# Attention with unnormalised probabilities: the inverse sums are stored and applied to the output in the finish stage

## The chip, the core and the metric

The kernel runs on one core of a Trainium2 chip. The metric is device time in microseconds (us), of one launch, all stages included. The engines are TensorE (PE in the rows, its weight loads PEld), VectorE (DVE), ScalarE (ACT), GpSimd (POOL) and SyncE (SP), which here only issues DMAs.

## What is computed

The input x is 64 sequences of 32 tokens of width 512. First comes attention over a paged cache, whose result is added to x; three linear layers with LoRA adapters (one adapter per sequence), each added to x, follow. Cut to the attention:

```python
q = rope(rmsnorm(x @ Wq.T))          # 32 heads of 128
k, v = rope(rmsnorm(x @ Wk.T)), x @ Wv.T    # 8 heads of 128
k_all = concat(k_cache[block_table], k)     # 512 cached + 32 new keys
v_all = concat(v_cache[block_table], v)
scores = q @ k_all * SCALE, masked beyond cache_seqlens
probs = softmax(scores, axis=-1)
o = probs @ v_all
x = x + o @ Wo.T
x = x + L1(x);  x = x + L2(x);  x = x + L3(x)
```

Softmax is exp(score - max) divided by its sum over the 544 keys. The division is by one number per query row, so it may be done on the probabilities or on the output o.

## The kernel before

Three functions run one after the other, each in a block of its own that all engines enter and leave together: `project` (q, k and v, to scratch in DRAM), `attend`, and `finish` (the output projection and the three layers). The change touches the last two.

**attend.** One unit is one key head of one sequence: 128 query rows (4 query heads of 32 tokens) against 544 keys; there are 64 x 8 = 512 units. Every engine runs the same loop over units, written out for 16 (two sequences, PAIR) inside a hardware loop, and each takes a unit at its own lag. For unit u:
- ScalarE rounds keys and queries (`split_high`, L686), VectorE takes the remainder (`split_low`, L748), PE makes scores of six matmuls (L805 to L807) into PSUM.
- VectorE adds the mask and finds the largest (`mask_scores`, L758); ScalarE takes the exponential and the sum of it in one go (L695), into `probs` and `sums`.
- VectorE inverts the sum (L767), scales the 512 cached columns of `probs` in place (L772), and the 32 new ones into `probs_new` (L777). `probs_scaled` counts these for PE.
- PE turns `probs` (four transposes, L821; the new keys of four heads together, L828), ScalarE copies them out (L702, L708), PE multiplies by V (L846, L858) into PSUM as D x rows, ScalarE copies `oT` (L716) and SP stores it to `scratch["o"]` (L593).

V's rows are gathered on GpSimd's queue (L668): per sequence it waits until the last gather has landed, prepares indices (L649), the mask (L655) and the new rows (L664), and issues four gathers of 512 KB. Keys and queries come on SP's queue, sixteen pages of 128 KB and more per sequence.

**finish.** 16 tiles of 128 tokens (four sequences). A tile's output projection runs in 8 chunks of 4 heads. SP loads a chunk of o into `o_raw` (two buffers; 128 partitions x 4 sequences x 512 B, L1014) once the chunk two earlier is split; ScalarE rounds it (`oh`, L1073), VectorE takes the remainder (`ol`, L1127), PE runs 12 matmuls (L1195). Between chunks of tile t stand steps of tile t-1 (`chain`): transposes of x, the adapter's hidden values, base weights, and sums into x (L1156, behind chunks 1, 4 and 6); behind chunk 7 the projection's sum (L1176). In VectorE's order the split of chunk c+1 comes ahead of the chain step of slot c.

Wo and the base weights come as 40 pieces of 256 KB through the ring `stage` of STAGES buffers: load (L1010), rounding (L1095), remainder (L1163). Pieces 0 to 31 go in the first tile, four per chunk. Pieces 32 to 35 are loaded at the end of tile 0 and split at the start of tile 1; pieces 36 to 39 are loaded at its chunk 1 and split at its chunk 2. SP waits ahead of piece p for `w_lo_ready` of p - STAGES + 1:

```python
for p in loads_of(t, c):
    wait(sp, w_lo_ready, p - STAGES + 1)
```

## Time and profile before

| | us |
|---|---|
| median of 3 runs (2550.3 to 2555.38) | 2550.86 |
| the profiled execution | 2541.39 |
| its span, first to last instruction | 2539.4 |
| project | 0 to about 670 |
| attend | about 673 to 1939 |
| finish, first tile | about 1940 to 1990 |
| finish, the rest | 1990 to 2539 |

The page gives PE 95% busy, VectorE 72%, ScalarE 65%, GpSimd 54%. PE's busy time is of matmuls in a pipeline, so it says that PE had work, not that it ran at its peak. The chain of work that ended last is followed back from the last instruction; a row of it names an engine and line, or a DMA. The granted TensorE clock of the span is 0.987 of 2.4 GHz.

### The profile page before, as it was taken

The numbers are of one execution on the slowest core, as the hardware profiler recorded it, in microseconds if no ns is written. First come the engines' busy times: TensorE is split into PE (matmuls) and PEld (weight loads), VectorE is DVE, ScalarE is ACT, GpSimd is POOL, SyncE is SP. The second block draws the span as 40 slices with busy tenths as digits, with TensorE's granted clock in tenths as the row PEclk, the third lists the DMA queues.
The fourth block names the chain that finished last, engine by engine and source line by source line (L and its number), as shares of the span: only waits on it lengthen the run. The fifth ranks groups of instructions, "written<-read, shape, count | busy, mean of one in ns | idle before, by whom it ended". The sixth has DMA issues, their size and how long they took to land. (4 is left out here: it accounts for less than half of the span.)

```text
span 2539.4 us, 56665 instructions
## 1 busy us (share of the span) xinstructions
PE 2409.6 (95%) x15904; PEld 2126.6 (84%) x15904; DVE 1839.6 (72%) x3953; ACT 1645.6 (65%) x4298; POOL 1378.9 (54%) x1482
## 2 busy tenths in 40 slices
PE   8999999999499999999999999999997999999998
PEld 7777777777399999999999999999996677777776
DVE  4499999999488888989899989989886422222222
ACT  4466666666487888888888888988886422222221
POOL 0399999999434445444444444444443444444443
PEclk9999999999799999999999999999998999999999
DMA  5233333333688887788888888887885533323331
GB/s 190 99 96 96 96 109 96 95 96 95 229 290 296 281 299 267 265 300 284 273 294 287 286 276 279 306 274 268 299 286 180 172 94 99 101 90 103 96 97 61
DMA packets 418708, 495.40 MB, mean 195 GB/s; under 512 B 35986, under 2 KB 339138, under 8 KB 416068
## 3 DMA queue, kind: packets, MB, share of 16 engines
q1 hardware_dynamic: 372868, 347.19, 42.2%
q0 software_dynamic: 45760, 147.31, 16.7%
q8 instruction: 29, 0.48, 0.1%
q14 instruction: 51, 0.42, 0.1%
HBM read 290.94 MB, written 88.08 MB: 149 GB/s over the span
## 5 line engine op out<-in xcount | busy, mean ns | idle before, releaser
L846 PE MATMUL banks<-a_probsT,a_v 128*128 128x128 f32 x4096 | 545.6, 276 | 32.8 <-DMA a_v<-in_v_rows,a_vrow_now 29.2
L846 PEld LDWEIGHTS banks<-a_probsT,a_v 128*128 128x128 f32 x4096 | 499.1, 192 | 40.6 <-issue 38.2
L748 DVE TENSOR_TENSOR a_kqlo<-a_kqraw,a_kqhi 128x672 fp32r<-128x672 f32 x512 | 438.3, 856 | 37.2 <-ACT a_kqhi L686 37.0
L758 DVE CUSTOM_DVE_ANT_0 a_scores<-banks,a_mask 128x544 f32<-128x544 f32 x512 | 368.2, 719 | 118.5 <-PE banks L807 97.6
L686 ACT CAST a_kqhi<-a_kqraw 128x672 fp32r<-128x672 f32 x512 | 382.2, 747 | 24.5 <-DMA a_kqraw<-in_k_cacheT 24.5
L702 ACT COPY a_probsT<-banks 128x512 f32<-128x512 f32 x512 | 301.6, 589 | 145.5 <-PE banks L821 144.4
L695 ACT ACTIVATE a_probs<-a_scores,a_nmax 128x544 f32<-128x544 f32 x512 | 387.6, 757 | 6.2 <-DVE a_nmax L758 3.4
L805 PE MATMUL banks<-a_kqhi 128*128 128x272 f32 x1024 | 339.2, 331 | 30.3 <-DVE a_kqlo L748 30.3
L1056 POOL DMA_INDIRECT f_down<-in_down,f_down_now x192 | 216.5, 1128 | 246.2 <-PE banks L1237 200.8
L668 POOL DMA_INDIRECT a_v<-in_v_rows,a_vrow_now x256 | 271.8, 1062 | 113.5 <-issue 61.4
L441 PE MATMUL banks<-p_wh,p_xh 128*128 128x512 f32 x768 | 315.0, 410 | 8.8 <-DVE p_wl L343 7.7
L821 PE MATMUL banks<-a_ident,a_probs 128*128 128x128 f32 x2048 | 308.1, 273 | 13.5 <-ACT a_probsT L702 12.7
L441 PE MATMUL banks<-p_wl,p_xh 128*128 128x512 f32 x768 | 301.4, 392 | 0.0
L441 PE MATMUL banks<-p_wh,p_xl 128*128 128x512 f32 x768 | 300.7, 392 | 0.0
L807 PE MATMUL banks<-a_kqhi,a_kqlo 128*128 128x272 f32 x1024 | 297.1, 290 | 0.0
L806 PE MATMUL banks<-a_kqlo,a_kqhi 128*128 128x272 f32 x1024 | 296.3, 289 | 0.0
L406 DVE TENSOR_TENSOR p_normed<-p_rotated,p_rinv 128x512 f32<-128x512 f32 x160 | 271.6, 1697 | 30.4 <-POOL p_rinv L258 29.0
L649 POOL COPY a_vrow_now<-a_vrow 128x4 int32 (+1 forms) x64 | 20.1, 315 | 501.0 <-DMA a_v<-in_v_rows,a_vrow_now 500.0
L248 POOL TENSOR_TENSOR p_by_sin<-p_proj,p_sin_w 128x512 f32<-128x512 f32 x160 | 220.8, 1380 | 97.7 <-ACT p_proj L309 97.7
L772 DVE TENSOR_SCALAR a_probs<-a_probs,a_rsum 128x512 f32<-128x512 f32 x512 | 261.5, 511 | 0.0
L821 PEld LDWEIGHTS banks<-a_ident,a_probs 128*128 128x128 f32 x2048 | 243.2, 140 | 17.2 <-issue 15.8
L1195 PE MATMUL banks<-f_woh,f_oh 128*128 128x512 f32 x512 | 228.1, 446 | 22.0 <-DVE f_wol L1163 21.4
(125 smaller groups left out, 5020.4 us busy)
## 6 DMA issues: line engine op xcount, KB each, us to landing
a_kqraw<-a_kcache SPq DMA_DIRECT2D x880, 128.0 KB, 5.7
q_scratch<-p_rot_out SPq DMA_DIRECT2D x128, 256.0 KB, 2.3
a_kqraw<-q_scratch SPq DMA_DIRECT2D x64, 512.0 KB, 7.6
o_scratch<-a_oT SPq DMA_DIRECT2D x128, 256.0 KB
f_o_raw<-o_scratch SPq DMA_DIRECT2D x128, 256.0 KB, 2.8
a_kqraw<-in_k_cacheT SPq DMA_DIRECT2D x144, 128.0 KB, 4.9
p_wraw<-in_w_all SPq DMA_DIRECT2D x12, 1024.0 KB, 5.3
v_scratch<-p_vout SPq DMA_DIRECT2D x32, 256.0 KB, 2.0
```

The source lines that it names most:

```text
L441: last = pe.matmul(ps[:, n % 4, :], x_part[:, t // X_TILES, kt, cols], w_part[:, c, kt, :], start=(kt == 0 and x_part is xh and w_part is wh),
L668: pool.indirect_dma_start(v[:, par, j, :], None, a["v_rows"], bass.IndirectOffsetOnAxis(ap=vrow_now[:, par, j:j + 1], axis=0))\
L686: act.copy(kqhi[:, n % RING, :].rearrange("d (j s) -> d j s", s=PSIZE), kqraw[:, par, :, n % HK, :])\
L695: act.activation(probs[:, n % SLOTS, :], scores[:, par, :], ACT.Exp, bias=nmax[:, par:par + 1], scale=-1.0, accum_out=sums[:, n % 4:n % 4 ...
L702: act.copy(probsT[:, par, :, :].rearrange("k j q -> k (j q)"), ps[:, turn_bank(n), :])\
L748: dve.tensor_tensor(kqlo[:, n % RING, :].rearrange("d (j s) -> d j s", s=PSIZE), kqraw[:, par, :, n % HK, :], kqhi[:, n % RING, :].bitcast ...
L758: dve.tensor_tensor_reduce(scores[:, par, :].rearrange("q (a k) -> q a k", a=2), ps[:, 2 * par:2 * par + 2, 0:HALF_KEYS], mask[:, (n // HK ...
L805: pe.matmul(out, kqhi[:, slot, q_cols], kqhi[:, slot, keys], start=True, stop=False)
L806: pe.matmul(out, kqhi[:, slot, q_cols], kqlo[:, slot, keys], start=False, stop=False)
L807: last = pe.matmul(out, kqlo[:, slot, q_cols], kqhi[:, slot, keys], start=False, stop=True)
L821: last = pe.transpose(ps[:, turn_bank(n), P * j:P * j + P], probs[:, n % SLOTS, P * j:P * j + P], ident[:, :])
L846: last = pe.matmul(ps[:, OUT_BANK + half, P * place:P * place + P], v[:, b_par, j, D * (n % HK):D * (n % HK) + D], probsT[:, par, j, :], s ...
```

## The change

In `attend` PE takes the exponentials as they are. VectorE's scaling (L772) and its reciprocal per unit (L767) are gone; the new keys' 32 columns are copied into `probs_new` unscaled. `sums` holds 16 columns, one for each head and sequence of a pair. VectorE inverts 8 of them once per sequence into `rsum`, and once per pair of sequences turns `rsum` in 32x32 blocks into `rsumT`, which SP stores to a new DRAM tensor, `scratch["r"]` (16 KB per pair).

In `finish` SP loads, with each chunk of o, the inverses that belong to it: `r_now`, the same for all 128 partitions (a broadcast read), in pieces of 256 B, 256 KB written in all. VectorE multiplies `o_raw` by them in place, two instructions of 256 columns per chunk, and ScalarE's rounding waits for that (`o_scaled`) instead of the load. `r_now` takes 4 KB per partition; STAGES goes from 5 to 3, which frees as much.

```diff
         probs_new = sb("probs_new", [P, 2, HALF_HEADS, SEQ])
-        sums = sb("sums", [P, 4])
-        rsum = sb("rsum", [P, 4])
+        sums = sb("sums", [P, PAIR])
+        rsum = sb("rsum", [P, SEQ])
+        rsumT = sb("rsumT", [P, SEQ])
...
+            def store_rsum(b):
+
+                sp.wait_ge(rsum_turned, b + 2)
+                sp.dma_start(scratch["r"].rearrange("i p s -> (i p) s")[bass.ds(P // 2 * b, P), :], rsumT[:, :])\
+                  .then_inc(rsum_stored, 16)
...
                 if not is_number(b, 0):
                     store(b - 1)
+                if par == 0 and not is_number(b, 0):
+                    store_rsum(b - 2)
...
             store(BATCH - 1)
+            store_rsum(BATCH - 2)
+            sp.wait_ge(rsum_stored, 16 * BATCH // 2)
             for half in range(HALVES):
                 sp.wait_ge(o_stored[half], 16 * BATCH)
...
                 act.wait_ge(scores_masked, u + 1)
                 wait(act, probs_turned, u - SLOTS + 1)
-                wait(act, new_scaled, u - SLOTS + 1)
-                wait(act, rsum_ready, u - 3)
+                wait(act, new_gathered, u - SLOTS + 1)
+                place = 2 * (n % HK) + n % PAIR // HK
+                if n % HK == 0:
+                    wait(act, rsum_ready, 2 * i + n // HK - 1)
                 act.activation(probs[:, n % SLOTS, :], scores[:, par, :], ACT.Exp, bias=nmax[:, par:par + 1],
-                               scale=-1.0, accum_out=sums[:, n % 4:n % 4 + 1]).then_inc(probs_ready, 1)
+                               scale=-1.0, accum_out=sums[:, place:place + 1]).then_inc(probs_ready, 1)
...
             dve.memset(v[:, :, GATHERS, :], 0.0).then_inc(zeroed, 1)
+            dve.memset(rsum[:, :], 0.0).then_inc(zeroed, 1)
+            dve.wait_ge(zeroed, 2)
...
-            def invert_sum(i, n):
+            def gather_new(i, n):
                 u = PAIR * i + n
                 dve.wait_ge(probs_ready, u + 1)
-                dve.reciprocal(rsum[:, n % 4:n % 4 + 1], sums[:, n % 4:n % 4 + 1]).then_inc(rsum_ready, 1)
-
-            def scale(i, n):
-                u = PAIR * i + n
-                dve.wait_ge(rsum_ready, u + 1)
-                dve.tensor_scalar(probs[:, n % SLOTS, 0:CACHED], probs[:, n % SLOTS, 0:CACHED],
-                                  rsum[:, n % 4:n % 4 + 1], None, ALU.mult).then_inc(probs_scaled, 1)
                 group, place = (PAIR // HALF_HEADS) * i + n // HALF_HEADS, n % HALF_HEADS
                 if place == 0:
                     wait(dve, new_turned, group - 1)
-                dve.tensor_scalar(probs_new[:, (n // HALF_HEADS) % 2, place, :], probs[:, n % SLOTS, CACHED:KEYS],
-                                  rsum[:, n % 4:n % 4 + 1], None, ALU.mult).then_inc(new_scaled, 1)
+                dve.tensor_copy(probs_new[:, (n // HALF_HEADS) % 2, place, :], probs[:, n % SLOTS, CACHED:KEYS])\
+                   .then_inc(new_gathered, 1)
+
+            def invert_sums(i, n):
+
+                seq, cols = 2 * i + n // HK, slice(n // HK, PAIR, 2)
+                wait(dve, rsum_turned, 2 * i)
+                dve.reciprocal(rsum[:, cols], sums[:, cols]).then_inc(rsum_ready, 1)
+                if n == PAIR - 1:
+                    dve.wait_ge(rsum_ready, seq + 1)
+                    wait(dve, rsum_stored, 16 * i)
+                    dve.transpose(rsumT[:, :], rsum[:, :]).then_inc(rsum_turned, 2)
...
             def step(i, n):
-                if there(i, n - 4):
-                    invert_sum(i, n - 4)
                 if there(i, n - 3):
                     mask_scores(i, n - 3)
                 if there(i, n - 4):
-                    scale(i, n - 4)
+                    gather_new(i, n - 4)
+                    if n % HK == HK // 2 - 1:
+                        invert_sums(i - (n < HK // 2), (n - 4) % PAIR)
...
                 u, par = PAIR * i + n, n % 2
-                pe.wait_ge(probs_scaled, u + 1)
+                pe.wait_ge(probs_ready, u + 1)
...
-                    pe.wait_ge(new_scaled, u + 1)
+                    pe.wait_ge(new_gathered, u + 1)
...
         G = BPT * RANK
-        STAGES = 5
+        STAGES = 3
...
         o_raw = sb("o_raw", [P, 2, BPT, QUARTER, SEQ])
+        r_now = sb("r_now", [P, 2, 2, REP, 2 * SEQ])
...
         def _(sp):
+            def load_chunk(t, c):
+
+                sp.dma_start(as_loaded(o_raw, c % 2), o_chunk(t, c)).then_inc(o_loaded[c % 2], 16)
+                r = scratch["r"][bass.ds(2 * t, 2), :, :].rearrange("i (r x) s -> i r x s", r=REP)[:, :, 2 * c:2 * c + 2, :]
+                sp.dma_start(r_now[:, c % 2, :, :, :], r.rearrange("i r e s -> i r (e s)").unsqueeze(0)
+                             .to_broadcast([P, 2, REP, 2 * SEQ]))\
+                  .then_inc(o_loaded[c % 2], 16)
+
             for c in range(2):
-                sp.dma_start(as_loaded(o_raw, c), o_chunk(0, c)).then_inc(o_loaded[c], 16)
+                load_chunk(0, c)
...
                     if not (is_number(t, TILES - 1) and c + 2 >= CHUNKS):
                         sp.wait_ge(o_lo_ready, CHUNKS * t + c + 1)
-                        ahead = (t, c + 2) if c + 2 < CHUNKS else (t + 1, c + 2 - CHUNKS)
-                        sp.dma_start(as_loaded(o_raw, c % 2), o_chunk(*ahead)).then_inc(o_loaded[c % 2], 16)
+                        if c + 2 < CHUNKS:
+                            load_chunk(t, c + 2)
+                        else:
+                            load_chunk(t + 1, c + 2 - CHUNKS)
...
             def split_high(t, c):
                 n, par = CHUNKS * t + c, c % 2
-                act.wait_ge(o_loaded[par], 16 * (CHUNKS // 2 * t + c // 2 + 1))
+                act.wait_ge(o_scaled, 2 * n + 2)
                 wait(act, o_used, n - 1)
...
             def split_low(t, c):
                 n, par = CHUNKS * t + c, c % 2
+                dve.wait_ge(o_loaded[par], 32 * (CHUNKS // 2 * t + c // 2 + 1))
+                for i in range(2):
+                    o_two = o_raw[:, par, 2 * i:2 * i + 2, :, :].rearrange("d e h s -> d h e s")
+                    dve.tensor_tensor(o_two, o_two, r_now[:, par, i, :, :].rearrange("d h (e s) -> d h e s", e=2),
+                                      ALU.mult).then_inc(o_scaled, 1)
                 dve.wait_ge(o_hi_ready, n + 1)
...
+    scratch["r"] = nc.dram_tensor("r_scratch", (BATCH // 2, P, SEQ), F32, kind="Internal").ap()
```

Where the order moves. VectorE in the loop of attend, two units, before (L748 is the split, L758 the mask; `a_` names are attend's buffers):

```order
L767 RECIPROCAL a_rsum<-a_sums 128x1
L758 ISA a_scores,a_nmax<-banks,a_mask 128x544
L758 ISA a_nmax 128x1
L772 TENSOR_SCALAR a_probs<-a_probs,a_rsum 128x512
L777 TENSOR_SCALAR a_probs_new<-a_probs,a_rsum 128x32
L748 TENSOR_TENSOR a_kqlo<-a_kqraw,a_kqhi 128x672
L767 RECIPROCAL a_rsum<-a_sums 128x1
L758 ISA a_scores,a_nmax<-banks,a_mask 128x544
L758 ISA a_nmax 128x1
L772 TENSOR_SCALAR a_probs<-a_probs,a_rsum 128x512
```

VectorE in the same loop after, around the end of a pair of sequences (L786 is the copy of the new columns, L764 the split, L774 the mask):

```order
L786 COPY a_probs_new<-a_probs 128x32
L763 REGISTER_ALU
L764 TENSOR_TENSOR a_kqlo<-a_kqraw,a_kqhi 128x672
L63 REGISTER_ALU
L774 ISA a_scores,a_nmax<-banks,a_mask 128x544
L774 ISA a_nmax 128x1
L786 COPY a_probs_new<-a_probs 128x32
L63 ISA
L793 RECIPROCAL a_rsum<-a_sums 128x8
L795 REGISTER_ALU
L63 REGISTER_ALU
L797 STREAM_TRANSPOSE a_rsumT<-a_rsum 128x32
```

Per unit the reciprocal and the 512-column scaling are gone and the copy of 32 columns stands in the place of the second scaling; a reciprocal of 8 columns and a transpose stand once a pair as shown, and a reciprocal alone once more.

SP at the start of the finish stage, before (`f_stage` is the ring, `f_o_raw` the chunk of o):

```order
L1000 UNCONDITIONAL_BRANCH
L1003 DMA f_o_raw<-o_scratch 128x4x128 x2
L1010 DMA f_stage<-in_woT 128x512 x4
L1014 DMA f_o_raw<-o_scratch 128x4x128
L1010 DMA f_stage<-in_woT 128x512 x4
L1014 DMA f_o_raw<-o_scratch 128x4x128
```

SP at the same place after (L1025 and L1027 are `load_chunk`, `f_r_now` the inverses, L1039 the ring):

```order
L1021 UNCONDITIONAL_BRANCH
L1025 DMA f_o_raw<-o_scratch 128x4x128
L1027 DMA f_r_now<-r_scratch 128x8x64
L1025 DMA f_o_raw<-o_scratch 128x4x128
L1027 DMA f_r_now<-r_scratch 128x8x64
L1039 DMA f_stage<-in_woT 128x512 x4
L1025 DMA f_o_raw<-o_scratch 128x4x128
L1027 DMA f_r_now<-r_scratch 128x8x64
L1039 DMA f_stage<-in_woT 128x512 x4
L1025 DMA f_o_raw<-o_scratch 128x4x128
L1027 DMA f_r_now<-r_scratch 128x8x64
```

A load of `f_r_now` stands behind every load of `f_o_raw`, and two of them ahead of the first weight piece.

VectorE in tile 1 of the finish stage, before (L1176 is the projection's sum of tile 0, L1163 the pieces' remainder, L1127 the chunk's):

```order
L1127 TENSOR_TENSOR f_ol<-f_o_raw,f_oh 128x512
L1176 TENSOR_TENSOR f_x_now<-f_x_in,banks 128x512
L1163 TENSOR_TENSOR f_bwl<-f_stage,f_bwh 128x512 x4
L1127 TENSOR_TENSOR f_ol<-f_o_raw,f_oh 128x512
L1136 TENSOR_TENSOR f_xTl<-banks,f_xTh 128x512
L1127 TENSOR_TENSOR f_ol<-f_o_raw,f_oh 128x512
L1144 SCALAR_TENSOR_TENSOR f_hidden<-banks,f_own 64x128
L1156 TENSOR_TENSOR f_x_now<-f_x_now,banks 128x512
L1163 TENSOR_TENSOR f_bwl<-f_stage,f_bwh 128x512 x4
```

VectorE in tile 1 after (L1160 are the multiplies, L1163 the chunk's remainder, L1199 the pieces'):

```order
L1160 TENSOR_TENSOR f_o_raw<-f_o_raw,f_r_now 128x4x2x32 x2
L1163 TENSOR_TENSOR f_ol<-f_o_raw,f_oh 128x512
L1212 TENSOR_TENSOR f_x_now<-f_x_in,banks 128x512
L1199 TENSOR_TENSOR f_bwl<-f_stage,f_bwh 128x512 x4
L1160 TENSOR_TENSOR f_o_raw<-f_o_raw,f_r_now 128x4x2x32 x2
L1163 TENSOR_TENSOR f_ol<-f_o_raw,f_oh 128x512
L1172 TENSOR_TENSOR f_xTl<-banks,f_xTh 128x512
L1160 TENSOR_TENSOR f_o_raw<-f_o_raw,f_r_now 128x4x2x32 x2
L1163 TENSOR_TENSOR f_ol<-f_o_raw,f_oh 128x512
L1180 SCALAR_TENSOR_TENSOR f_hidden<-banks,f_own 64x128
L1192 TENSOR_TENSOR f_x_now<-f_x_now,banks 128x512
L1199 TENSOR_TENSOR f_bwl<-f_stage,f_bwh 128x512 x4
```

The multiplies (L1160) stand ahead of each chunk's remainder and behind the sum of the slot before (L1212 and L1192 are the sums now); the four base pieces stand behind the sum as they did.

## Rows read from the trace of the kernel before

**Rows 1.** four stretches: length; busy PE, PEld, DVE, ACT, POOL; PEclk, DMA share, GB/s
```profile
673.00:1940.00 1267.00, 1216.44 (x10368) 1204.20 (x10368) 1109.86 (x3072) 1086.19 (x2302) 577.12 (x691) 0.99 0.83 281
1940.00:1948.00 8.00, 0.00 (x0) 0.00 (x0) 1.24 (x2) 1.75 (x3) 3.76 (x7) 0.50 0.85 253
1948.00:1990.00 42.00, 31.99 (x100) 21.77 (x101) 29.34 (x49) 25.32 (x43) 20.83 (x19) 0.83 0.85 275
1990.00:2540.00 550.00, 540.12 (x2493) 415.30 (x2492) 156.13 (x270) 133.03 (x251) 248.69 (x253) 1.00 0.31 94
```

**Rows 2.** PE waits in attention, by releaser: us in total, times, longest
```profile
PE banks L846 <- DMA a_v<-in_v_rows,a_vrow_now: 29.2, 26, 2.1
PE banks L821 <- ACT a_probsT L702: 12.7, 14, 3.0
...
PE banks L821 <- DVE a_probs L772: 0.5, 1, 0.5
```

**Rows 3.** PE's timeline in attention, one group of four heads: start us, us
```profile
1399.99 0.38 PE L805 MATMUL banks<-a_kqhi 128*128 128x272 f32 x1
...
1409.33 0.38 PE L805 MATMUL banks<-a_kqhi 128*128 128x272 f32 x1
```

**Rows 4.** VectorE's groups in attention: busy us, mean ns, idle before
```profile
L772 DVE TENSOR_SCALAR a_probs<-a_probs,a_rsum 128x512 f32<-128x512 f32 x512 | 261.5, 511 | 0.0
...
L767 DVE RECIPROCAL a_rsum<-a_sums 128x1 f32<-128x1 f32 x512 | 79.6, 155 | 15.0 <-ACT a_probs L695 10.5
```

**Rows 5.** GpSimd's timeline over one gather of V
```profile
1414.95 0.19 POOL L649 COPY a_vrow_now<-a_vrow 128x4 int32 x1 [7.08 <-DMA a_v<-in_v_rows,a_vrow_now]
...
1434.68 0.22 POOL L649 COPY a_vrow_now<-a_vrow 128x4 int32 x1 [8.13 <-DMA a_v<-in_v_rows,a_vrow_now]
```

**Rows 6.** the gather instruction's line: duration ns min/median/max
```profile
L668 POOL DMA_INDIRECT a_v<-in_v_rows,a_vrow_now x256: 933/982/1648, 658.6 to 1913.0; - x128
```

**Rows 7.** the chain that ended last, finish stage: start us, us, what
```profile
1940.87 5.92 DMA f_stage<-in_woT
...
1976.79 6.22 DMA f_stage<-in_woT
...
2268.39 5.49 PE banks L1195 x24
...
2303.48 5.49 PE banks L1195 x24
```

**Rows 8.** the weight pieces' stage buffers, first tile: min/median/max ns
```profile
L1010 SPq DMA_DIRECT2D f_stage<-in_woT x32: 327/379/1263, 1940.9 to 1978.4; - x32
L1095 ACT CAST f_woh<-f_stage x32: 618/620/627, 1946.8 to 1984.9; 128x512 fp32r<-128x512 f32 x32
...
  PE banks L1195: 21.4, 10
...
DMA to landing us min/median/max: 2.7/4.2/6.8
```

**Rows 9.** SyncE's queue, 1000:1900 and 1990:2500: packets, MB, share of 16 engines
```profile
q1 hardware_dynamic: 145057, 157.64, 51.9%
...
q1 hardware_dynamic: 66067, 39.03, 25.3%
```

**Rows 10.** DMA issues of the page: count, KB, median us to landing
```profile
f_o_raw<-o_scratch SPq DMA_DIRECT2D x128, 256.0 KB, 2.8
```

**Rows 11.** VectorE's timeline in the finish stage, behind layer 2's sum
```profile
2268.49 0.69 DVE L1156 TENSOR_TENSOR f_x_now<-f_x_now,banks 128x512 f32<-128x512 f32 x1 [3.59 <-PE banks L1237]
2269.10 0.68 DVE L1127 TENSOR_TENSOR f_ol<-f_o_raw,f_oh 128x512 fp32r<-128x512 f32 x1
```

**Rows 12.** PE's timeline in the finish stage: first tile, and a steady one
```profile
1948.86 0.63 PE L1195 MATMUL banks<-f_woh,f_ol 128*128 128x512 f32 x1
...
1952.27 0.55 PE L1195 MATMUL banks<-f_woh,f_oh 128*128 128x512 f32 x1
...
2270.99 0.39 PE L1195 MATMUL banks<-f_woh,f_oh 128*128 128x512 f32 x1
```

More of the change, by code:

```diff
@@ L476, in attend @@
         OUT_BANK = 6
+        PAIR = 2 * HK
         def turn_bank(n, new=False):
@@ L535, in attend @@
         rsum_ready = sem("rsum_ready")
-        probs_scaled = sem("probs_scaled")
-        new_scaled = sem("new_scaled")
+        rsum_turned = sem("rsum_turned")
+        rsum_stored = sem("rsum_stored")
+        new_gathered = sem("new_gathered")
         oT_ready = sem("oT_ready")
-        PAIR = 2 * HK
         UNITS = BATCH * HK
@@ L935, in finish @@
         o_loaded = [sem("o_loaded0"), sem("o_loaded1")]
+        o_scaled = sem("o_scaled")
         o_hi_ready = sem("o_hi_ready")
```

## The prediction

> **What bounds the kernel now.** First read the stretches [rows 1]. TensorE (PE) is busy for 1216.4 of the 1267 us of attention, and for 540.1 of 550 us once the first tile of the finish stage is over. In between stand 8 us with no matmul, and 42 us of which PE fills 32. So PE sets the time nearly everywhere, except in the 50 us in which the finish stage fills up.
>
> The waits of PE in attention come next [rows 2]: 29.2 us for gathered V, 12.7 us for ScalarE's copy of the turned probabilities, and 0.5 us, once, for VectorE's scaled probabilities. That last row is the one the change removes. PE's timeline [rows 3] gives the floor: one group of four heads starts at 1399.99 and the next at 1409.33, 9.34 us with no wait inside, so 128 groups take 1195.5 us of the 1267. At most some 70 us are to be had in attention by anything that leaves PE's work as it is.
>
> In the finish stage the chain of waits [rows 7] shows what paces the first tile: loads of weight pieces, 5.92 us for the first and up to 6.22 later. A piece lands (median 4.2 us), ScalarE rounds it (0.62), VectorE takes the rest (0.68, [rows 11] for that shape), and only then is its stage buffer free for the next load. PE waits 21.4 us for these pieces [rows 8].
>
> **Part by part: attention.** VectorE loses the scaling (512 times 511 ns) and the single reciprocals (512 times 155 ns) [rows 4]: 261.5 + 79.6 = 341 us of its time. It gets back 64 reciprocals of 8 columns and 32 small transposes, about 10 us at the 155 ns of a one-column reciprocal each. The copy of the new keys' 32 columns remains. None of it is on PE's path, by [rows 2]: the work that covers it is PE's own 9.34 us per group. Direct gain: 0.5 us. ScalarE's wait on the inverses is of a sequence two earlier, long done. The store of the inverses is issued 32 times on SP's queue, behind the output stores, and its data are ready before those; some 0.4 us each (a weight load takes 0.38 us to issue, [rows 8]), in slack. Only the last one shows: it follows the last output store, and its landing holds the end of the stage by about 0.4 us.
>
> There is an indirect gain. GpSimd's gather of V is a chain of its own [rows 5]: from 1414.95 to 1434.68 it goes through its copies, the mask, four gathers, and 8.13 us of landing, 19.7 us per sequence, as long as PE's. A gather instruction takes 933 ns at best and up to 1648, median 982, so something stretches it at times [rows 6]. If VectorE's scaling is part of that, the four gathers and four copies get some 0.5 us shorter per sequence and part of the 29.2 us goes. I take a gain of 8 us. Ends: 0, if landing alone sets it, and 42, all waits of [rows 2].
>
> The Trainium skill, "SBUF — State Buffer", Who interferes with whom, says that tensor_scalar can run in a mode in which VectorE takes the port pair it shares with GpSimd, and whoever comes second stands still. By the spread in [rows 6] the trace agrees that something blocks now and then; the rule would make the gain the larger end rather than nothing.
>
> **Start of the finish stage.** Two broadcast loads of inverses now go ahead of the first weight pieces. Each writes 128 x 2 KB in pieces of 256 B: 1024 packets and 16 for the semaphore. Their price is bounded by SP's queue [rows 9]. In attention 145057 packets took 51.9% of 16 engines over 900 us, 51.5 ns each at a mean of 1087 B; in the finish stage 66067 took 25.3% over 510 us, 31.2 ns each at 591 B. The line through both gives 17.5 ns at 256 B: 1040 x 17.5 / 16 = 1.14 us per load. If small packets cost what 591 B do, it is 2.0 us. Two loads ahead of the first piece (which lands 5.92 us after issue, [rows 7]) cost 2 us, as the fourth and fifth piece no longer share the queue. Ends 0 and 5.
>
> **First tile.** The ring of stage buffers shrinks from 5 to 3. Now 32 pieces are rounded from 1946.8 to 1985.5, 1.21 us each [rows 8], so a buffer turns over in 5 x 1.21 = 6.0 us: 4.2 landing, 0.62, 0.68, and 0.5 of issue and turn. With 3 in flight less is queued, but an inverse load stands ahead of every fourth piece: I take a landing of 3.6, turnover 5.5, 1.84 us a piece, 58.9 us for 32. That is **+20 us**. Ends: landing 2.8 (the least is 2.7), 50 us, +11; landing 4.2 + 1.1, 75 us, +37. PE's own 12 matmuls per four pieces need only 12 x 0.43 = 5.1 us even at the low clock, so they hide.
>
> **Two late pieces.** Piece 35 now waits on SP until VectorE has finished piece 32, and that stands in VectorE's order behind the first tile's last sum. So SP is held, with the next chunk's load behind it. From that sum: 0.69 for piece 32, 0.5 issue, 3.6 landing, 0.62, 0.69, then two multiplies 0.7, cast 0.62, rest 0.69: 8.1 us until chunk 1 is ready. PE meanwhile has chunk 0 (12 matmuls, half of a piece of 5.49 us in [rows 7]) and a transpose, some 3 us: **+5 us**. Piece 39 waits likewise for piece 36 in tile 1, behind a layer's sum: +5.5. Ends for both 6 and 14. After such a gap PE runs at 1.2 GHz for a while: the granted clock was 0.50 in the idle 8 us and 0.83 in the 42 us behind it [rows 1], and eight matmuls took from 1948.86 to 1952.27 there, 0.43 us each instead of 0.23 (5.49 us for 24) [rows 7, 12]: 1.7 us; two gaps, +3.5.
>
> **Steady tiles.** Each chunk gets two multiplies of 256 columns, 0.34 us each from the 0.6 us between starts behind a 512-column one [rows 11]. Mostly they lie beside PE. One place does not hide them: behind a layer's sum. Now the sum starts at 2268.49 and the rest of the next tile's first chunk at 2269.10, its cast long done [rows 11]; PE begins that chunk after chunk 7, at 2270.99 [rows 12]. With the change the multiplies, then the cast (0.62), then the rest (0.69) follow from 2269.10: 2269.10 + 0.7 + 0.1 + 0.62 + 0.05 + 0.69 + 0.1 = 2271.35, late by 0.36 us. At the sums of layers 0 and 1 and of the projection PE has a transpose (0.36 us) more to do, and it comes out even. With a restart I take 0.6 us a tile, 14 tiles: **+8 us**. Ends 0 and 25. The loads: 1.14 us per chunk of 4.39 us (a tile takes 35.1 us, [rows 7]) adds 26% to a DMA share of 0.31 [rows 1]. An output load lands in 2.8 us [rows 10], the inverses behind it in about 3.9; loop of a buffer 0.1 + 3.9 + 2.2 = 6.2 us for two chunks, of which the tightest pair lasts 5.5 us plus a 0.36 us transpose, others 7 and more. Even.
>
> The Trainium skill, "DMA: Bandwidth & Descriptors", Specifications, says that below 512 B the DMA engines read, modify and write, and lose their rate. No row here has data packets that small. By that rule at twice the 31 ns the sum would be the second rival's.
>
> **Sum.** −8 −0.5 +0.4 +2 +20 +10.5 +3.5 +8 = **+36 us**. The profiled execution took 2541.4 us, so 2577; it lies 9.5 us under the median of the runs, 2550.9, which is what is predicted: **2587 us**.
>
> **Rivals.**
> *Attention pays for it (faster).* If VectorE's scaling is what makes V late, all 42 us of waits in [rows 2] go. With the low ends elsewhere (+0.4 + 0 + 11 + 6 + 2 + 0 = 19) this gives −23: 2528. It decides the sign from a gain of 20 us in attention. For it: V's chain is as long as PE's. Against: in [rows 5] 8.13 us of the period is landing, which VectorE does not touch. 8%.
> *Small packets or one hot row (much slower).* All 128 partitions read the same 2 KB of r_scratch. At 62 ns a packet a load takes 4.0 us; with the 0.31 x 4.39 = 1.4 us there is now, 5.4 us a chunk against PE's 4.39: the finish stage is bound by DMA, +1.0 x 120 = +120, and the first tile +25 more: 2730. 12%.
> *Packets at the 591 B price (somewhat slower).* 2.0 us a load, landing 4.8, loop 7.1 us against 5.9 in the tightest pair: 1.2 us a tile, +17, and +8 in the first tile: 2612. 17%.
> *No change.* Ring and multiplies at their low ends, +19, against a gain of 20: 2550. 6%.
>
> **Numbers.** The forecast, 2565 to 2605, has 57%. Faster by over 0.2% (5 us, about what a measurement of this kernel can tell from no change) 8%, within 6%, slower 86%. For 8 in 10 the range takes in the third rival and the low ends down to 2555: 2555 to 2640.
>
> **What would show it.** Ring: the weight pieces' first to last cast, 38.6 us now, near 59. Late pieces: two waits of PE of about 5 us within the first 20 us of tile 1. Steady: a tile of 35.1 us becomes 35.7, with PE waiting for the rest of chunk 0. Inverse loads: landing near 4 us, and a DMA share near 0.57 in the steady tiles; over 0.9 is the second rival. Attention: V waits near 20 us, first score to last 1255 us. The forecast is wrong if the ring's loads land much faster with three in flight, or if the broadcast loads cost more than the line says.

## The result, and the profile after

| | before | changed |
|---|---|---|
| median of 4 runs each, us | 2552.03 | 2793.4 |
| ratio, 95% interval | | 1.0944 (1.0925 to 1.0963) |
| profiled execution, its span, us | 2541.4, 2539.4 | 2796.7, 2794.8 |

The change costs 241 us where +36 were forecast (2587, range 2555 to 2640). The sign was right, the size far off.

The stretches of the changed kernel, to be held against [rows 1] (length; busy PE, PEld, DVE, ACT, POOL; PEclk, DMA share, GB/s):

```profile
673.00:1940.00 1267.00, 1217.63 (x10367) 1208.56 (x10365) 841.98 (x2142) 1078.02 (x2301) 567.55 (x698) 0.99 0.83 282
1940.00:1950.00 10.00, 0.00 (x0) 0.00 (x0) 1.45 (x3) 0.62 (x1) 0.00 (x0) 0.50 0.49 143
1950.00:2000.00 50.00, 20.67 (x48) 13.50 (x48) 18.46 (x34) 12.33 (x20) 16.56 (x19) 0.62 0.43 128
2000.00:2060.00 60.00, 27.28 (x69) 18.50 (x70) 21.96 (x39) 16.69 (x29) 0.00 (x0) 0.66 0.49 150
2060.00:2700.00 640.00, 524.42 (x2174) 388.94 (x2174) 217.11 (x443) 114.23 (x217) 206.41 (x226) 0.93 0.43 115
```

Attention is as it was for PE, with VectorE 268 us less busy (1109.9 to 842.0). The finish stage is another one: PE idles for 116 of 640 us in what was the steady part, and for over half of the 110 us ahead of it. No engine is full there, and the DMA share is only 0.43. That looks like a latency. Of VectorE's waits one stands out, that of the multiplies for their load: 292.7 us over the whole run (busy us, mean ns | idle before):

```profile
L1160 DVE TENSOR_TENSOR f_o_raw<-f_o_raw,f_r_now 128x256 f32<-128x256 f32 x256 | 97.4, 422 | 292.8 <-DMA f_r_now<-r_scratch 292.7
```

The chain of waits shows how it repeats (start us, us, what):

```profile
2295.66 9.26 DMA f_r_now<-r_scratch
...
2305.29 0.43 DVE f_o_raw L1160
...
2305.74 0.63 ACT f_oh L1104
...
2306.40 0.70 DVE f_ol L1163
...
2307.25 0.37 SPq L1025
...
2307.81 9.55 DMA f_r_now<-r_scratch
...
2320.24 9.42 DMA f_r_now<-r_scratch
```

A load of inverse sums lands after 9.5 us, then come the multiplies, the cast and the rest, 2.3 us from landing to the next issue on SP, then SP's two issues; and again 9.5 us. The loop takes 12.4 us (2307.81 to 2320.24) for its two chunks, 6.2 us a chunk where PE needs 4.4. The DMA issues of the page say the same of all 128 loads (count, KB, median us to landing):

```profile
f_o_raw<-o_scratch SPq DMA_DIRECT2D x128, 256.0 KB, 5.1
f_r_now<-r_scratch SPq DMA_DIRECT2D x128, 256.0 KB, 9.5
```

[rows 10] had 2.8 for the first; my estimate for the second was 3.9. Yet the packets are not long. SP's queue in 2150:2650 (packets, MB, share of 16 engines):

```profile
q1 hardware_dynamic: 135010, 49.64, 38.2%
```

That is 0.382 x 16 x 500 us / 135010 = 22.6 ns each at a mean of 368 B, where the line of the prediction gives 22.1. What takes the 9.5 us is not in the packets' own durations.

The weight pieces queue behind these loads. The first tile, as in [rows 8]:

```profile
L1126 ACT CAST f_woh<-f_stage x32: 617/618/622, 1950.3 to 2044.2; 128x512 fp32r<-128x512 f32 x32
...
  PE banks L1231: 74.4, 13
...
DMA to landing us min/median/max: 2.7/8.5/13.2
```

To see where time goes, I split each span at two kinds of event: the end of the last V matmul of attention, and the starts of VectorE's sum of the projection (f_x_now<-f_x_in), one a tile. Those of the changed kernel's second and third tile stand in VectorE's timeline so:

```profile
2103.76 0.68 DVE L1212 TENSOR_TENSOR f_x_now<-f_x_in,banks 128x512 f32<-128x512 f32 x1
2154.45 0.69 DVE L1212 TENSOR_TENSOR f_x_now<-f_x_in,banks 128x512 f32<-128x512 f32 x1
```

A tile's column below runs from the sum of the tile before to its own. All kernels of this study, in us, one profiled execution each; what the runs of the next section changed is said there:

| kernel | attention ends | start + first tile | second | others, mean | span |
|---|---|---|---|---|---|
| before | 1936.4 | 52.4 | 37.3 | 35.05 | 2539.4 |
| changed | 1930.5 | 117.0 | 56.3 | 47.75 | 2794.8 |
| e1_own_rows | 1917.5 | 76.2 | 51.7 | 35.65 | 2567.2 |
| e2_one_kb | 1919.7 | 92.5 | 54.7 | 36.5 | 2600.6 |
| e3_ring_only | 1939.6 | 66.2 | 48.5 | 35.05 | 2567.6 |
| e4_no_loads | 1922.5 | 80.3 | 48.6 | 35.65 | 2573.4 |
| e5_four_copies | 2038.5 | 79.9 | 53.0 | 36.2 | 2701.0 |
| e6_copies_ring5 | 2067.7 | 65.0 | 46.0 | 36.15 | 2707.3 |
| e10_early | 2026.4 | 66.3 | 41.1 | 35.55 | 2654.4 |
| e9_attend_only | 1925.1 | 50.0 | 37.0 | 35.1 | 2526.0 |
| e8_four_groups | 1931.0 | 78.0 | 52.7 | 36.05 | 2589.2 |
| e11_one_row | 1928.8 | 81.4 | 52.4 | 35.7 | 2584.9 |
| e14_bulk_copies | 1950.0 | 80.8 | 45.4 | 37.75 | 2627.4 |
| e15_one_copy | 1925.4 | 72.1 | 45.3 | 35.15 | 2557.9 |
| e16_pieces_4kb | 1922.5 | 120.7 | 67.5 | 49.4 | 2824.8 |
| e17_pieces_4352b | 1922.8 | 78.5 | 51.7 | 35.75 | 2576.1 |
| e18_padded | 1936.8 | 78.7 | 52.0 | 35.7 | 2589.8 |
| e19_one_copy_padded | 1931.6 | 71.5 | 39.5 | 35.15 | 2557.5 |
| e20_padded_ring5_early | 1933.2 | 64.0 | 42.8 | 35.15 | 2554.8 |
| e21_weights_sooner | 1929.8 | 65.8 | 41.0 | 35.15 | 2551.3 |

So of the changed kernel's +255.4 us of span, −5.9 are attention, +64.6 start and first tile, +19.0 the second, +177.8 the other fourteen. Attention's end moves by 19 us between e1 and e18, whose attention differs only in where the inverses are stored, so medians, not single spans, carry the verdicts on it.

### The profile page after: what moved, and what is told of

It is laid out like the page before. It is cut to its first block and busy times, and to the rows that moved or that the text cites. A ratio compares the mean times of both kernels' runs of the same rounds, so it can differ in the third digit from the quotient of the medians.

```text
span 2794.8 us, 56209 instructions
## 1 busy us (share of the span) xinstructions
PE 2484.7 (89%) x15904; PEld 2168.0 (78%) x15904; DVE 1672.6 (60%) x3282; ACT 1636.9 (59%) x4298; POOL 1343.2 (48%) x1482
## 5 line engine op out<-in xcount | busy, mean ns | idle before, releaser
L774 DVE CUSTOM_DVE_ANT_0 a_scores<-banks,a_mask 128x544 f32<-128x544 f32 x512 | 370.5, 724 | 374.4 <-PE banks L826 327.3
L865 PE MATMUL banks<-a_probsT,a_v 128*128 128x128 f32 x4096 | 546.5, 277 | 27.7 <-DMA a_v<-in_v_rows,a_vrow_now 19.1
L764 DVE TENSOR_TENSOR a_kqlo<-a_kqraw,a_kqhi 128x672 fp32r<-128x672 f32 x512 | 442.4, 864 | 50.6 <-ACT a_kqhi L698 50.0
L1231 PE MATMUL banks<-f_woh,f_oh 128*128 128x512 f32 x512 | 249.4, 487 | 204.8 <-DVE f_ol L1163 130.3
L1104 ACT CAST f_oh<-f_o_raw 128x512 fp32r<-128x512 f32 x128 | 79.2, 619 | 587.4 <-DVE f_o_raw L1160 587.4
L1087 POOL DMA_INDIRECT f_down<-in_down,f_down_now x192 | 196.6, 1024 | 432.3 <-PE banks L1273 385.9
L1231 PEld LDWEIGHTS banks<-f_woh,f_oh 128*128 128x128 f32 x512 | 109.6, 214 | 269.1 <-DVE f_ol L1163 145.1
L1160 DVE TENSOR_TENSOR f_o_raw<-f_o_raw,f_r_now 128x256 f32<-128x256 f32 x256 | 97.4, 422 | 292.8 <-DMA f_r_now<-r_scratch 292.7
```

What stands on the lines that cost most here:

```text
L764: dve.tensor_tensor(kqlo[:, n % RING, :].rearrange("d (j s) -> d j s", s=PSIZE), kqraw[:, par, :, n % HK, :], kqhi[:, n % RING, :].bitcast ...
L774: dve.tensor_tensor_reduce(scores[:, par, :].rearrange("q (a k) -> q a k", a=2), ps[:, 2 * par:2 * par + 2, 0:HALF_KEYS], mask[:, (n // HK ...
L865: last = pe.matmul(ps[:, OUT_BANK + half, P * place:P * place + P], v[:, b_par, j, D * (n % HK):D * (n % HK) + D], probsT[:, par, j, :], s ...
L1231: last = pe.matmul(ps[:, par, :], o_part[:, c % 2, h, :], w_part[:, QUARTER * c + h, :], start=(c == 0 and h == 0 and o_part is oh and w_p ...
```

## The experiments

### Four edits, one at a time

e1_own_rows: the same 1024 pieces a load, but each partition reads its own row of another tensor. The rows of the partitions lie 4096 B apart; the eight pieces within a row lie 512 B apart.

```diff
-                r = scratch["r"][bass.ds(2 * t, 2), :, :].rearrange("i (r x) s -> i r x s", r=REP)[:, :, 2 * c:2 * c + 2, :]
+                r = scratch["q"][bass.ds(2 * t, 1), :, :, :].rearrange("o d (g x) s -> d (o g) (x s)", g=2 * REP)
```

> The changed kernel, but each of the 128 partitions reads its own eight pieces of 256 B (from the stored queries, 4 KB apart) in place of the same 2 KB for all; the number and size of the pieces stay, and the output is multiplied by wrong numbers. Theory SAME ROWS (the load is slow because all partitions read the same addresses): landing of the second load falls from 9.5 us to about 4, time near 2600 us. Theory SMALL PIECES (1024 pieces of 256 B are what is slow, whatever they read): landing stays near 9.5, time stays near 2790 us.

e2_one_kb: the inverse sums stored as (pair, x, row, s), so that a chunk needs two runs of 1 KB.

```diff
-                sp.dma_start(scratch["r"].rearrange("i p s -> (i p) s")[bass.ds(P // 2 * b, P), :], rsumT[:, :])
+                sp.dma_start(scratch["r"][bass.ds(i, 1), :, :, :].rearrange("o x r s -> (o r) x s"), rsumT[:, :])
```

> The changed kernel with another layout of the stored inverses, so that a chunk's are two runs of 1 KB: all partitions still read the same 2 KB, in 256 pieces of 1 KB in place of 1024 of 256 B. SMALL PIECES: landing about 4 us, finish stage as predicted before, 2590 to 2610 us. SAME ROWS: the same addresses are read as often in bytes, landing stays above 8 us and time above 2750 us.

e3_ring_only: the kernel before with `STAGES = 3`.

> The kernel before with a ring of 3 stage buffers instead of 5 and nothing else. By the prediction: first tile +20 us (11 to 37), two late pieces +8 without the multiplies, low clock +3: 2575 to 2590 us. If the ring is covered (less in flight, faster landing), under 2565 us.

e4_no_loads: the changed kernel with only the first two loads of inverses.

> The changed kernel with only its first two loads of inverses; later chunks are multiplied by those, so most of the output is scaled wrongly. Takes away the loads, keeps multiplies, ring of 3 and order. Both theories of the load: all that the loads cost is gone, 2575 to 2595 us (ring and late pieces +30, multiplies +8, attention -5). If instead the multiplies and the new order on VectorE were the cause, it stays above 2700 us.

Measured against the kernel before (2544.6 in these runs): e1 1.0128 (1.0075 to 1.0182), e2 1.0264 (1.0227 to 1.0301), e3 1.0121 (1.0085 to 1.0157), e4 1.0138 (1.01 to 1.0176). The medians are 2575.2, 2608.3, 2572.9 and 2577.4 us; e3 came out 2 us under its range, e4 within it.

e1 takes nearly the whole excess away with the pieces' count and size unchanged; what is left is what e3 and e4 have too. Its steady part (2100:2500) and its waits for the load, over the whole run:

```profile
2100.00:2500.00 400.00, 396.65 (x1817) 303.45 (x1816) 178.34 (x371) 96.38 (x181) 185.17 (x190) 1.00 0.62 155
...
  DMA f_r_now<-q_scratch: 15.8, 12
```

A share of 0.62 with 155 GB/s, against 0.43 and 115: the engines can do more, and small pieces are not the cause. e4, with no loads but the first two, has the same 35.65 us a tile. e2 reads the same bytes as often, in a quarter of the pieces. Its 2608.3 us lie in the range of SMALL PIECES, which e1 excludes, and far under that of SAME ROWS; yet it is 33 us slower than e1, and its multiplies wait 61.2 us for the load, in 47 times, over the whole run. I took SHARED ROWS (many readers of the same bytes) for the likelier.

### Shared rows, tried by copies, and the cost of their stores

> Computes the whole reference. As e2_one_kb (the inverse sums laid out so that a chunk needs 1 KB runs), but four copies of them are stored and each is read by 32 partitions alone, with one load of its own; the ring of weight pieces stays at three. Theory SHARED ROWS (the load is dear because many partitions read the same bytes of DRAM): a run is read 32 times and not 128 times, so that of the 61 us of waits for the load in e2_one_kb less than 15 are left, and the time is that of e1_own_rows and e4_no_loads: 1.012 to 1.016 of the kernel before, some 2575 to 2580 us. Rival FRESH TENSOR (it is dear since the rows lie in a tensor of their own, or since a broadcast load as such is slow): four loads of a quarter each cost as much as one or more, the waits of 61 us stay, and the time is 1.026 or above, 2608 us or more.

```diff
-                sp.dma_start(scratch["r"][bass.ds(i, 1), :, :, :].rearrange("o x r s -> (o r) x s"), rsumT[:, :])\
-                  .then_inc(rsum_stored, 16)
+                for copy in range(R_COPIES):
+                    sp.dma_start(scratch["r"][copy, bass.ds(i, 1), :, :, :].rearrange("o x r s -> (o r) x s"),
+                                 rsumT[:, :]).then_inc(rsum_stored, 16)
```

> Computes the whole reference. e5_four_copies with a ring of weight pieces that is five deep again in the first tile (the two lost buffers are tiles that lie idle then: the second buffer of x_now, xT, and for the last pieces x_in). By my sum the first tile gives back 20 us of its +23 and the late pieces and the low clock 14; what is left of +36 in that part is a start that is some 2 us later. So: attention -15, start +2, steady tiles +8, together -5 us: 0.998 of the kernel before (0.995 to 1.002). If the ring is not the reason for the long first tile, the time stays at 1.012.

> Computes the whole reference. e6_copies_ring5, and ahead of each layer's sum on VectorE (three a tile) the two multiplies of the next chunk but one are done, while VectorE waits for TensorE anyhow, so that the casts and splits of that chunk start without them. Theory: the +0.6 us a tile in the steady tiles is the delay of TensorE behind the split of the chunk that follows a layer's sum; it goes, and the time is 8 us below e6_copies_ring5: 0.995 of the kernel before (0.991 to 0.999). Rival: the 0.6 us is the multiplies' own time at every chunk, or contention in SBUF with TensorE's reads, and nothing changes against e6_copies_ring5.

> The attention of the changed kernel (unnormalised probabilities, inverse sums stored) and the finish of the kernel before, which uses no inverse sums, so that the output is left unscaled. It measures what the edit in the attention is worth by itself. Forecast in the prediction: -8 us. By the traces of the changed kernel and of the first three experiments that keep its attention, the first new V matmul to the last takes 1231 to 1244 us against 1248: -4 to -18, mean -13. So 0.9949 of the kernel before (0.993 to 0.998). If it were no gain at all (the spread of TensorE's waits), 1.000.

Measured: e5 1.0775 (1.0731 to 1.0819), e6 1.0582 (1.054 to 1.0624), e10 1.0556 (1.0514 to 1.0598), e9 0.9937 (0.9918 to 0.9956).

e5, e6 and e10 missed by about 6%, and not in the finish stage: attention ends at 2038 in e5 where it ended at 1920 in e2. (The profiled execution of e5 was the fastest of four, 2702.8 us; the others took up to 2757.) On the question that e5 was built for, it lies between its two theories, under 15 us of waits for the load and 61: it waits 44.3 us, in 33 times. The first tile went from 92.5 to 79.9. By the packet records of 2150:2450 a 1 KB packet took 82 ns on average in e2 and 54 ns in e5. So for the 1 KB form, fewer readers of a run may well help; but e5 also splits a load into four, and no run here parts the two.

Why attention is longer: SP's timeline of e5 over one sequence (start us, us, count):

```profile
1411.44 10.43 SPq L581 DMA_DIRECT2D a_kqraw<-a_kcache  x16
1422.17 1.40 SPq L589 DMA_DIRECT2D a_v_new<-v_scratch  x2
1423.88 1.51 SPq L596 DMA_DIRECT2D o_scratch<-a_oT  x2
1425.64 3.01 SPq L604 DMA_DIRECT2D r_scratch<-a_rsumT  x4
1428.92 1.35 SPq L574 DMA_DIRECT2D a_kqraw<-q_scratch  x1
```

SP issues 22 DMAs a sequence, which take it some 15 us here, gaps included; a sequence lasts 19.5 us in the kernel before (1248 us for 64). Four stores take 3.0 us every second sequence, and what is queued behind them is issued later. In 1300:1600 ScalarE waits 22.4 us, 7 times, for its output buffer to be stored, against 0.3 in e2 and 4.7 in the kernel before:

```profile
ACT a_oT L733 <- DMA o_scratch<-a_oT: 22.4, 7, 3.8
```

The count of stores, and what waits for them, is all that differs from e2 in attention, and e14 below, with one store a pair again but for the last two pairs, ends attention at 1950. So the stores cost the 119 us. That they do it by SP's time is argued and not shown: over 1300:1600 the issues themselves take 186 us in e5 and 192 in e2, and how the 119 us split among the waits I didn't separate. The prediction took SP's queue for slack; the attention has room for one store per pair and not for four. Within the finish stage the ring of e6 gave back 15 us in the first tile (79.9 to 65.0) and 7 in the second (53.0 to 46.0), though the first tile stayed 13 above the kernel before.

e9 isolates the attention: −16 us (−0.63%, interval −0.44 to −0.82%), within its range. PE's waits differ from one execution to the next. Here are those of e9 for gathered V and for ScalarE's copy, and then the same two of the changed kernel, whose attention is the same ([rows 2] had 29.2 and 12.7; total us, times, longest):

```profile
PE banks L865 <- DMA a_v<-in_v_rows,a_vrow_now: 28.1, 21, 2.4
PE banks L840 <- ACT a_probsT L716: 3.7, 3, 2.3
```

```profile
PE banks L865 <- DMA a_v<-in_v_rows,a_vrow_now: 19.1, 11, 2.2
PE banks L840 <- ACT a_probsT L716: 11.8, 9, 3.7
```

Then the same tensor and pieces as e1, with only the sharing changed (own is the slice of e1 cut to row 0):

```diff
-                             r[:, :, 64 * (c % 2):64 * (c % 2) + 64])\
-                  .then_inc(o_loaded[c % 2], 16)
+                             own.to_broadcast([P, 2 * REP, 2 * SEQ])).then_inc(o_loaded[c % 2], 16)
```

> As e1_own_rows (256 B pieces out of the q scratch tensor in place of the inverse sums, output wrong in its numbers), the same count and size of pieces, the same tensor, one load a chunk; the only edit is that all 128 partitions read the pieces of row 0 and not each its own. Theory SHARED ROWS: the load lands after 9 to 10 us as in the changed kernel, and the time is 2750 to 2800 us. Rival PLACE (the inverse sums' own tensor, its 4 KB strides or its fresh contents make the changed kernel's load dear): as e1_own_rows, 2575 us.

> As e1_own_rows (256 B pieces out of the q scratch tensor in place of the inverse sums, so the output is wrong in its numbers), but four loads a chunk, each of them for 32 partitions which all read the same eight pieces of one row: a piece is read 32 times, where e1_own_rows reads it once and the changed kernel 128 times. Theory SHARED ROWS: the cost grows with the number of reads of the same bytes, so it lies between 2575 us and 2793 us, near the lower end: 2590 to 2650 us. Rival ONE LOAD (the number of reads within one DMA, not the bytes, is what queues): as e1_own_rows, 2575 us, plus at most 10 us for three more issues a chunk on SP.

e11: 1.0137 (1.0095 to 1.0179), 2581.4 us, where PLACE put it; e8: 1.0164 (1.0125 to 1.0202), 2588.2 us, just between its two ranges, of which the higher began at 2590. In e11's steady part:

```profile
  DMA f_r_now<-q_scratch: 7.4, 9
...
DMA to landing us min/median/max: 3.4/3.7/5.8
```

128 partitions read the same 2 KB, and the load lands in 3.7 us, close to the 3.9 of the prediction. SHARED ROWS has fallen as the cause of the 9.5 us.

> Computes the whole reference. e10_early, whose three further stores per two sequences had cost SP 3.0 us of issuing in an attention that waits for SP: here one store per two sequences as in the change, and the three further copies of the inverse sums are made by one DMA from DRAM to DRAM near the end of the attention. A chunk's four loads become two, each for all partitions, 32 of which read the same copy. Against the kernel before: attention -15, start +3, first tile +13 (e10_early's was 72 us against 52, with 1.9 us of SP a chunk for its four loads, now 1.0), steady tiles +3: 1.001, 0.995 to 1.006. If the attention of e10_early was long for another reason than SP's issues, 1.04.

> Computes the whole reference. e14_bulk_copies with one copy alone, as e2_one_kb: 128 partitions read the same 1 KB runs. SHARED ROWS: e2_one_kb lost 16 us against e1_own_rows in the first tile and 0.8 us in each steady tile; both stay, so that it is 20 to 27 us above e14_bulk_copies: 1.009 of the kernel before (1.004 to 1.015). If the ring of five and the earlier multiplies hide the load, it is as fast as e14_bulk_copies.

e14: 1.0307 (1.0279 to 1.0334), outside both of its figures; e15: 1.0058 (1.0038 to 1.0077). One copy is far better than four, and at first sight that is the opposite of what sharing would do. Waits of VectorE for the load in 2100:2500, e14, then e15's landing:

```profile
  DMA f_r_now<-r_scratch: 120.6, 64
```

```profile
DMA to landing us min/median/max: 3.2/5.2/6.3
```

In e14 each load reads from four copies that lie 512 KB apart. That turned me to the distances between the pieces. The step was a lucky one, for e14 differs from e15 in something else as well: its loads name the four copies as the outermost dimension of what they read. By the packet records of 2100:2500 a load of e14 comes with 4 semaphore writes, one of e15 with 16, and of the 1 KB packets of 2150:2450 3.2 are under way at a time in e14 (mean over the time with any) and 7.6 in e15. So e14's loads were served by far fewer of the 16 DMA engines, by these figures four. An estimate: 256 packets a chunk of 47.7 ns over four engines take 3.1 us, those of e15 at 89 ns over sixteen 1.4 us. e14 against e15 therefore decides neither on sharing nor on distance.

### The distance between the pieces

In the changed kernel the eight pieces of a chunk lie 4096 B apart (the four rows of a pair) and 16384 B (the two pairs).

Below are the source lines of e11_one_row (-) and, for the eight pieces, of e16_pieces_4kb (+); e17_pieces_4352b cuts the same tensor, taken flat, into rows of 1088 words (4352 B):

```diff
-                r = scratch["q"][bass.ds(2 * t, 1), :, :, :].rearrange("o d (g x) s -> d (o g) (x s)", g=2 * REP)
+                r = scratch["q"][bass.ds(2 * t, 1), 0:2 * REP, :, :].rearrange("o d h s -> (o d) (h s)")
```

> As e11_one_row (256 B pieces out of the q scratch tensor in place of the inverse sums, output wrong in its numbers; all 128 partitions read the same eight pieces), but the eight pieces lie 4096 B apart, at the head of eight rows, as four of them each do in the changed kernel, and not 512 B apart in one row. Theory DISTANCE (pieces read many times at a power of two from one another get in each other's way in DRAM): the load lands after 9 to 10 us and the time is 2750 to 2800 us. Rival TENSOR (something of the inverse sums' own tensor): 3.8 us and 2581 us, as e11_one_row.

> As e16_pieces_4kb, but 4352 B between the pieces (4096 + 256). DISTANCE: if it is the power of two that hurts, the load lands after 4 us and the time is 2575 to 2590 us; if it is that the pieces lie in eight rows of DRAM at all, as e16_pieces_4kb. TENSOR: 2581 us, as both.

e18_padded is the changed kernel with padding in the scratch tensor (its store and its load follow the new shape, not shown):

```diff
-    scratch["r"] = nc.dram_tensor("r_scratch", (BATCH // 2, P, SEQ), F32, kind="Internal").ap()
+    scratch["r"] = nc.dram_tensor("r_scratch", (BATCH // 2, REP, SEQ + 2, SEQ), F32, kind="Internal").ap()
```

> Computes the whole reference. The changed kernel with two rows of 128 B of padding behind each 32 in the tensor of inverse sums, so that the pieces of a chunk lie 4352 B (and the two pairs 17408 B) apart in place of 4096 and 16384 B; nothing else. DISTANCE with the power of two as the cause: landing near 4 us, 2575 to 2590 us, 1.012 to 1.018 of the kernel before, which is the 36 us that the prediction had. TENSOR, or eight rows at whatever distance: 2793 us, 1.09.

> Computes the whole reference. e15_one_copy (1 KB runs, ring of five, earlier multiplies) with the two runs of a chunk 16896 B apart in place of 16384 B. e15_one_copy took 14 us more than the kernel before, and all of that in the first two tiles (72 and 45 us against 52 and 37), where the load landed after 7.0 us and the weight pieces after 6.1. DISTANCE: both land sooner, the first tile takes 60 to 65 us and the second 40: 1.000 of the kernel before (0.997 to 1.003). TENSOR: 1.006, as e15_one_copy.

Measured: e16 1.1069 (1.104 to 1.1099), 2825.4 us; e17 1.0108 (1.0081 to 1.0136), 2580.1 us; e18 1.0139 (1.0111 to 1.0168), 2589.8 us; e19 1.0033 (1.002 to 1.0047). e17 and e18 fell where DISTANCE with the power of two put them, e16 25 us above its upper end; e19 lies between what the theories gave it. e16 in 2100:2500 (VectorE's waits, then landing), another tensor with other data:

```profile
  DMA f_r_now<-q_scratch: 180.2, 61
...
DMA to landing us min/median/max: 8.4/9.5/10.7
```

and e18, the tensor of inverse sums, 256 B more between the pieces:

```profile
  DMA f_r_now<-r_scratch: 4.2, 7
...
DVE f_o_raw L1161 <- DMA f_r_now<-r_scratch: 4.2, 7, 1.1
```

So the excess is settled for these kernels: it comes with pieces 4096 B apart that are all read by all 128 partitions in one load. In e11 the pieces are read 128 times and lie close, and it is gone; in e1 the rows of the 128 partitions lie 4096 B apart and each is read once, and it is gone. (One cell is missing: in e1 the eight pieces of a partition lie 512 B apart, and no run gave each partition pieces of its own 4096 B apart.) The packet records show where the time is. Of the 256 B packets of 2150:2450, 3.6 are under way at a time in the changed kernel and 3.4 in e16 (mean over the time with any), against 9.8 in e11 and 10.2 in e18, at nearly the same duration each: they are spread out, not longer. e19's 512 B more between two runs of 1 KB changed little (landing 4.9 against 5.2 us, the second tile 39.5 against 45.3), so the 16384 B are not what made 1 KB runs slower than eight padded pieces. Why those land after 5 us stays open; their packets are longer than the 46 ns that half of them take (mean 89 ns in e15, 54 in e5 with its copies). e14's distance of 512 KB I didn't vary.

### The other terms, with the cause gone

> Computes the whole reference. e18_padded (1.0139 of the kernel before) with the ring of five of e6_copies_ring5 and the earlier multiplies of e10_early. By the prediction's terms: ring +20 and late pieces and clock +14 go, the multiplies' +8 falls to +1 (e19_one_copy_padded has 35.2 us a tile against 35.1), attention -13 and start +2 stay: -10 us, 0.996 of the kernel before. By e19_one_copy_padded, which has the same ring and kept 75 us in its first tile, the ring gives back less than I priced: 1.001. I take 0.999, range 0.996 to 1.003.

> Computes the whole reference. e20_padded_ring5_early, with the second chunk's two loads issued behind the first four weight pieces in the first tile, not ahead of them. SP issued the first weight piece 2.4 us earlier then (0.5 and 1.8 us are the two issues), and in e18_padded TensorE waited up to 13 us for the first split weights: 2 us below e20_padded_ring5_early. Rival: the second chunk's data are late instead, and nothing is gained.

e20: 1.0025 (1.0013 to 1.0037), e21: 1.0029 (1.0013 to 1.0045). Both are 6 to 7 us slower than the kernel before; e20 lies near the upper end of its range, and the sooner weights of e21 brought nothing that its interval shows. Against e18 the ring and the earlier multiplies gave back 15 us in the first tile, 9 in the second and 0.55 us in each other tile. What stays is the first tile's 64.0 us against 52.4, and the second's 42.8 against 37.3. The first tile's stretch in e20 shows why the ring can't give all back (PE's waits for split weights; landing of the pieces in `stage`, in 1930:2045):

```profile
PE banks L1259 <- DVE f_wol L1227: 30.6, 7, 13.2
...
DMA to landing us min/median/max: 3.0/5.2/6.7
```

PE waited 21.4 us for split weights before [rows 8] and waits 30.6 now. The pieces landed in 4.2 us before and take 5.2 with the inverse loads between them. No version here beats the kernel before; only e9's attention does, and that one leaves the output unscaled.

## Why the prediction was wrong, point by point

- **Inverse loads: wrong, and this is the step that failed.** "An output load lands in 2.8 us, the inverses behind it in about 3.9; loop of a buffer 6.2 us [...] Even." The packets' time was right (22.6 ns, the line 22.1 at their mean of 368 B), the landing was 9.5 us and the loop 12.4. I worked a landing out from packet durations alone, which came out where the pieces don't lie 4096 B apart (e11, 3.7 us; e18, 4.2 us of waits in 400), and the profile of before had no load of scattered pieces that all partitions read, which could have shown more. "Even" was generous besides: the loop of 6.2 us was already longer than the tightest pair's 5.5 + 0.36, so no error in the landing had room. The load cost 169 us in the fourteen steady tiles (47.75 us each against e1's 35.65), where the sum had nothing, and some 40 us in the first tile (117.0 against 76.2), since weight pieces stood behind these loads (8.5 us landing, 32 casts in 94 us and not 59).
- **The second rival** named the place ("one hot row") with a wrong mechanism and wrong price. It expected a DMA share over 0.9 at 62 ns a packet; the share is 0.43. A row that is merely hot costs nothing (e11). Its time, 2730, was the nearest of all and still 63 short. The sentence on the Trainium skill ("DMA: Bandwidth & Descriptors", Specifications), by which pieces below 512 B lose their rate, is not borne out as the cause: e1, e11, e17 and e18 read 256 B pieces at no loss that shows beyond the 1.4% which the other edits explain. Some rate they do lose, as a 256 B packet of e1 took 20 ns and one of 512 B 28 ns, but not to the 62 ns that the prediction took from that sentence.
- **The other terms' sum held, its parts less so.** e18_padded is the whole change without the 4096 B: 1.0139, or +35 us (28 to 43), where the sum said +36. By e1's span, term by term: start and first tile +23.8 (forecast +22), second tile +14.4 (late pieces and low clock, +14), other tiles +8.4 (+8). The late pieces show in e1's second tile as PE's waits for the rest of a chunk, 8.5 us in 4 times, the longest 6.2, at a granted clock of 0.88. That e18 came so near +36 is in part luck: attention gained some 8 us more than forecast, and by e18's span the finish stage cost 50 us where the terms had 44.
- **Ring of three alone**: e3 +31 us (22 to 40); in its span +13.8 in the first tile (forecast +20, which had an inverse load in every fourth place) and +11.2 in the second.
- **Steady tiles**: PE waits for the rest of a chunk behind a layer's sum; moving the multiplies ahead of that sum (e15, e19, e20) brought 35.7 back to 35.2. A multiply took 0.42 us, not 0.34.
- **Attention: right in sign, half in size.** −16 us (−11 to −21) against −8.5. Its mechanism is only partly seen: the gather's median went from 982 ns ([rows 6]) to 955 in e9, 0.1 us a sequence where I took 0.5, and its longest was still 1646 ns. PE's waits for V were 19.1 us in the changed kernel, near the 20 forecast, but 28.1 in e9, and from 16.1 (e1) to 28.8 (e11) among kernels with the same attention, against 29.2 and 35.7 in the two traces with the old one (before and e3). So part of the gain is in those waits, and where the rest lies stays open. The larger end, which I had tied to the rule on the shared port in the Trainium skill ("SBUF — State Buffer", Who interferes with whom), did not come: with the scaling gone the longest gathers are as long as before.
- **SP's queue** in attention was taken as slack. For the one store a pair of the change it was; with four, e5's attention ended 119 us later.

## What to carry to other kernels

Before a DMA reads one small block into all partitions, look at the distances between its pieces in DRAM: where they are 4096 B, pad the scratch tensor by a few rows (512 and 4352 B were harmless here, and larger powers of two were not parted from the rest), and look at the landing, not at packet times or the DMA share. When a tensor moves from an engine's work to a load inside a double-buffered loop, the price is the loop's latency, so ask at what landing time the loop becomes the bound (here some 6 us on average: two chunks of 4.39 us less 2.3 for the multiplies, cast and rest and less 0.56 for the issues; the tightest pair leaves less) and how far the estimate is from it. And count the issues of a queue per iteration before calling it slack.

## What the hardware did that was not expected

- A load of 256 KB, eight pieces of 256 B read by each of 128 partitions, landed after 9.5 us with the pieces 4096 B apart (changed kernel, e16) and after 3.7 us with 512 B between them (e11); with 4352 B VectorE waited 6.3 us (e17) and 4.2 us (e18) for it in 400 us, with 4096 B 180. A packet's duration hardly differs: 22.4 ns in e16 and 23.8 in e11 over 2150:2650, by the same reckoning as above. Fewer are under way at a time. What holds them back was not measured.
- Rows 4096 B apart that are each read once, by one partition each (e1), showed nothing of it.
- A load whose source names four copies as its outermost dimension (e14) came with 4 semaphore writes and not 16, and VectorE waited 120.6 us for it in 400, against 49.2 with one copy (e15).
- Other transfers slow down with it: output loads 2.8 to 5.1 us, weight pieces up to 13.2 us.
- A DMA issue held SP for 0.38 us in the finish stage [rows 8]; in e5's attention sixteen in a row went out 0.65 us apart (10.43 us).
